# Low halves of the normalised rows and of the last stage's weights: VectorE's fused two-tile instruction in place of the plain subtraction

## The chip, the cores and the metric

The kernel runs on all 8 cores of one Trainium2 chip. The cores don't talk to each other: each computes 128 of the 1024 output rows and recomputes whatever else of its sequence it needs. The time is the device time of the slowest core in microseconds (us). A core has five engines that run side by side: TensorE (PE in the profile; its weight loads are PEld), VectorE (DVE), ScalarE (ACT), GpSimd (POOL) and SyncE (SP), which starts the DMAs.

## What is computed

Two layers with adaptive layer norm on `x` of shape 2 x 512 x 512, in float32. Layer 0 is attention of 32 heads (plain and latent keys and values) and a mixture of three experts; layer 1 is attention and a gated MLP of width 1376. Cut to what matters:

```python
def layernorm(x): return (x - mean(x)) / sqrt(var(x) + 1e-5)

h = layernorm(x) * (1 + ca) + sa          # layer 0
x = x + ga * attention_0(h)               # rotary q, k; plain + latent heads
h = layernorm(x) * (1 + cb) + sb
x = x + gb * experts(h)                   # 3 experts, top 2
h = layernorm(x) * (1 + ca) + sa          # layer 1
x = x + ga * attention_1(h)
h = layernorm(x) * (1 + cb) + sb
x = x + gb * ((silu(h @ Wg.T) * (h @ Wu.T)) @ Wd.T)
```

`sa, ca, ga, sb, cb, gb` are a small product `silu(c) @ wmod` for each layer.

## The kernel before

TensorE multiplies in a reduced float32 format (`fp32r`), so each matrix is held as a high half (the value rounded to that format) and a low half (the value less its high half), and `mm3` (L59 to L64) adds three products: low by high, high by low, high by high. The high half is a copy by ScalarE, the low half a subtraction of two tiles by VectorE or GpSimd. `hi_done`, `hi_step` and the like are the semaphores that hand a high half to the engine that subtracts; `lo_done`, `pool_lo` and `vector_lo` hand the low half to TensorE.

There are four stages, one after another, each with an instruction stream per engine written out by hand in the order in which it runs: `latent_attention` (0 to about 815 us), `experts` (to about 915 us), `own_attention` (to about 1080 us) and `gated_mlp` (the last 42 us). Each begins with a layer norm (class `Norm`). In it TensorE transposes the normalised rows into four banks of 128 features (`c` = 0 to 3), VectorE (L202) or ScalarE (L213) scales each bank into `h`, ScalarE copies it to `hT.hi` (L217), and VectorE subtracts, in `Norm.low` (L190 to L194): `hT.lo = h - hT.hi`. TensorE waits for `lo_done[c]` before its first products. The tiles are 128 x 512 in the first three stages and 128 x 128 in the last. In the first norm VectorE also computes the modulation there, with `tensor_tensor_reduce` on two SBUF tiles (L654).

At the same time ScalarE and GpSimd split the stage's weights (`split_low`: L469, L971, L1339). In `gated_mlp` the split of the weights is shared: 24 pieces of gate and up weights (three column cuts of 512, 512 and 352) and 11 pieces of the down weights. ScalarE makes the high half of each (`high`, L1712); the low half of piece `n` is made by GpSimd where `by_pool[n]` is true (14 pieces) and by VectorE otherwise (21 pieces), both in `low(eng, n, done)` at L1691 to L1694. TensorE takes the pieces in order, and ScalarE may be at most 8 pieces ahead of it.

`tensor_tensor_reduce` is what the diff calls the fused two-tile instruction: it writes `(a op0 b) * scale` and keeps a running `op1` over the row. The program holds it as two instructions: the pass over the tiles (`CUSTOM_DVE_ANT_0` in the profile, `ISA` with two outputs in the program's order) and a read of the running result into one column (`DVE_READ_ACCUMULATOR2_ANT`, `ISA` with one output), which also carries the increment of the semaphore. The attention stages use it for the masked scores and their row maxima (L673).

Of the kernel before, what the change touches and what calls it, by code (L numbers as in the profile page):

```python
# [17 lines left out]
F32 = mybir.dt.float32  # L18
F32R = mybir.dt.float32r
ACT = mybir.ActivationFunctionType  # L20
ALU = mybir.AluOpType
# [3 lines left out]
P = 128  # L25
D = 512
B, S = 2, 512
NC = D // P
# [9 lines left out]
LOWEST = -3e38  # L38
# [28 lines left out]
class Split:  # L67


    def __init__(self, hi, lo):  # L70
        self.hi, self.lo = hi, lo
# [38 lines left out]
        eng.wait_ge(sem, n)  # L110


def keep_busy(pe, bank, ident, times):


    for _ in range(times):
        pe.transpose(bank[:, 0:P], ident[:], ident[:])


class Norm:  # L120
# [4 lines left out]
    def __init__(self, sc, name, x, ps, ident, shift, scale, hT, tiles):  # L125
        self.x, self.ps, self.ident = x, ps, ident
        self.shift, self.scale, self.hT, self.tiles = shift, scale, hT, tiles
        self.x_n = self.h = None
        self.stats, self.mean_var = sc.sb(name + "_stats", [P, tiles, 6]), sc.sb(name + "_mean_var", [P, tiles, 2])
        self.offset, self.std, self.rstd = (sc.sb(f"{name}_{n}", [P, tiles, 1]) for n in ("offset", "std", "rstd"))  # L130
        self.eps = sc.sb(name + "_eps", [P, 1])
        self.stats_done, self.mean_done, self.eps_done, self.std_done, self.rstd_done, self.offset_done = (
            sc.sem(f"{name}_{n}") for n in ("stats_done", "mean_done", "eps_done", "std_done", "rstd_done", "offset_done"))
        self.turned, self.hi_done = sc.sem(name + "_turned"), sc.sem(name + "_hi_done")
        self.xn_done = [sc.sem(f"{name}_xn_done{t}") for t in range(tiles)]
        self.h_done = [sc.sem(f"{name}_h_done{c}") for c in range(NC)]
        self.lo_done = [sc.sem(f"{name}_lo_done{c}") for c in range(NC)]
# [52 lines left out]
    def low(self, dve, c):  # L190
        dve.wait_ge(self.h_done[c], 1)
        dve.wait_ge(self.hi_done, c + 1)
        dve.tensor_tensor(self.hT.lo[:, c], self.h[:, c], self.hT.hi[:, c].bitcast(F32),
                          ALU.subtract).then_inc(self.lo_done[c], 1)  # L194

    def vector(self, dve, before=lambda c: None, lag=1):

# [22 lines left out]
def latent_attention(nc, a, ident, modT, gates, hT, acc, x, ps_wide, ring, norm, next_norm, prefetch):  # L220
# [85 lines left out]
    with Scope(nc, "a0") as sc:  # L306
# [467 lines left out]
        def _(pe):  # L774
# [93 lines left out]
            pe.wait_ge(ident_in, 16)  # L868
            norm.rows_tensor(pe)
            keep_busy(pe, ps_t[:, 0], ident, 18)  # L870
            project(("lq", 0, 0))
            for s in STEPS:
                scores(s)
                if s < U:
                    transposes(s - 1, 0)
                out_product(s - LAG, 0)
                out_product(s - LAG, 1)
                output(s - 2)
                if s >= U:
                    transposes(s - 1, 0)  # L880
                out_product(s - LAG, 2)
                out_product(s - LAG, 3)
                transposes(s - 1, 1)
                if s == 1:
                    keep_busy(pe, ps_o, ident, 24)
                transposes(s - 1, 2)
                for item in items(s):
                    if s == 0 and item[0] == "q":
                        keep_busy(pe, ps_o, ident, 14)
                    project(item)  # L890
# [355 lines left out]
def own_attention(nc, a, ident, modT, gates, hT, acc, x, ps_wide, ring, raw_in, norm, x_own, wide_weights, w_in):  # L1246
# [15 lines left out]
    with Scope(nc, "a1") as sc:  # L1262
# [52 lines left out]
        with nc.Block() as block:  # L1315
# [114 lines left out]
            def _(dve):  # L1430
# [46 lines left out]
                for g in range(-1, GROUPS):  # L1477
                    if g + 1 < GROUPS:
                        if g >= 0:
                            copy(("q", g + 1), q_rows)  # L1480
                        low(("k", g + 1))
                        if g < 0:
                            copy(("q", g + 1), q_rows)
                            copy(("vT", g + 1), vT)
                    if g >= 0:
                        for pc in range(PARTS):
                            pT_low(g, pc)
                    if g + 1 < GROUPS:
                        low(("qT", g + 1))
                        if g >= 0:  # L1490
                            copy(("vT", g + 1), vT)
                        maxima(g + 1, 0)
                        maxima(g + 1, 1)
                        probabilities(g + 1, 0)
                        probabilities(g + 1, 1)
                    if g >= 0:
                        dve.wait_ge(o_hi, g + 1)
                        dve.tensor_tensor(heads_first(oT.lo[:]), tiles_first(ps_o), heads_first(oT.hi[:]).bitcast(F32),
                                          ALU.subtract).then_inc(o_lo, 1)
                    if g + 1 < GROUPS:  # L1500
                        low(("v", g + 1))
# [111 lines left out]
def gated_mlp(nc, a, ident, modT, gates, ps_wide, hT, x_own, wide_weights, w_in, out, y_out):  # L1613
# [5 lines left out]
    pieces = [(w, i, c) for i in range(len(CUTS)) for w in ("g", "u") for c in range(NC)] + [("d", 0, f) for f in range(FC)]  # L1619
# [4 lines left out]
    by_pool = [n < POOL_FIRST and n != EARLY or n % 3 == 2 for n in range(len(pieces))]  # L1624
# [4 lines left out]
    with Scope(nc, "mlp") as sc:  # L1629
# [3 lines left out]
        x_n, h, h_split = sc.sb("x_n", [P, 2, D]), sc.sb("h", [P, NC, P]), sc.split("h_split", [P, NC, P])  # L1633
        gate, act_rows = sc.sb("gate", [P, FF]), sc.sb("act_rows", [P, FF])
        aT = sc.split("aT", [P, FC, P])
        y = sc.sb("y", [P, D])
        ps_g, ps_y = sc.ps("ps_g", [P, 3, 512]), sc.ps("ps_y", [P, 512])
        ps_u, ps_t = ps_wide[:, 0:3], ps_wide[:, 3]
        down_in = [sc.sem(f"down_in{i}") for i in range(2)]
# [7 lines left out]
        def rows_of(f):  # L1647
            return min(P, FF - f * P)

        def source(n):  # L1650
            w, i, c = pieces[n]
            return wd[0:rows_of(c), c, :] if w == "d" else weights[w, i][:, c, :]

        def split_piece(n):

            w, i, c = pieces[n]
            rows, columns = (rows_of(c), D) if w == "d" else (P, CUTS[i][1] - CUTS[i][0])
            half = hT if n % SLOTS < NC else more
            return half[0:rows, n % NC, 0:columns]
# [16 lines left out]
        with nc.Block() as block:  # L1676
# [14 lines left out]
            def low(eng, n, done):  # L1691
                hi, lo = split_piece(n)
                eng.wait_ge(hi_step, n + 1)
                eng.tensor_tensor(lo, source(n), hi.bitcast(F32), ALU.subtract).then_inc(done, 1)  # L1694

            @block.gpsimd
            def _(pool):
                for n in range(len(pieces)):
                    if by_pool[n]:
                        low(pool, n, pool_lo)  # L1700
# [40 lines left out]
            def _(dve):  # L1741
                norm.rows_vector(dve, lambda t: None)
                low(dve, EARLY, vector_lo)
                norm.vector(dve)

# [14 lines left out]
                for n in range(before_turns):  # L1760
                    for i in range(len(CUTS)):
                        if n == cut_end[i] + AHEAD:
                            product(i)
                            if i >= 1:
                                low_turn(i - 1)
                    if not by_pool[n] and n != EARLY:
                        low(dve, n, vector_lo)
# [139 lines left out]
```

## Time and profile before

| what | value |
|---|---|
| three timed runs | 1126.67, 1135.9, 1224.77 us (median 1135.9) |
| the profiled execution, its own time | 1124.36 us |
| its span on the slowest core (core 7) | 1122.1 us |
| spans of the 8 cores | 1114.8 to 1122.1 us |
| mean granted TensorE clock of the cores | 0.973 to 0.978 |
| TensorE matmul busy | 1041.7 us (93%) |
| VectorE busy | 816.5 us (73%) |
| GpSimd busy | 657.0 us (59%) |

The span runs from the first to the last instruction of a core; 2.3 us lie around it. All times below are of core 7 in that one execution. A duration in the profile runs from an instruction's start to its end; instructions of one engine can overlap by some hundredths of a microsecond.

### The profile page before, as it was taken

The numbers are of one execution on the slowest core, as the hardware profiler recorded it, in microseconds if no ns is written. First come the engines' busy times: TensorE is split into PE (matmuls) and PEld (weight loads), VectorE is DVE, ScalarE is ACT, GpSimd is POOL, SyncE is SP. The second block draws the span as 40 slices with busy tenths as digits, with TensorE's granted clock in tenths as the row PEclk, the third lists the DMA queues.
The fourth block names the chain that finished last, engine by engine and source line by source line (L and its number), as shares of the span: only waits on it lengthen the run. The fifth ranks groups of instructions, "written<-read, shape, count | busy, mean of one in ns | idle before, by whom it ended". The sixth has DMA issues, their size and how long they took to land. (4 is left out here: it accounts for less than half of the span.)

```text
span 1122.1 us, 17603 instructions; the slowest of 8 cores (1114.8 to 1122.1 us)
## 1 busy us (share of the span) xinstructions
PE 1041.7 (93%) x5437; PEld 874.1 (78%) x5437; DVE 816.5 (73%) x1828; ACT 670.8 (60%) x1550; POOL 657.0 (59%) x511
## 2 busy tenths in 40 slices
PE   3989999999989999999998999999888878999987
PEld 2778888888878888888887888888666666888765
DVE  5358877877887887888688677868859754555557
ACT  4557755765755675576475566746367226667454
POOL 3656845764664585467467556737366507686353
PEclk8999999999999999999999999999998899999989
DMA  9211422242141223213221212211142025665561
GB/s 248 64 29 57 96 65 76 56 115 66 39 122 39 76 66 105 66 50 111 76 57 57 57 39 57 67 40 37 38 133 76 19 75 143 158 160 151 149 191 56
DMA packets 76810, 94.86 MB, mean 85 GB/s; under 512 B 5712, under 2 KB 40528, under 8 KB 76720
## 3 DMA queue, kind: packets, MB, share of 16 engines
q1 hardware_dynamic: 76720, 93.75, 30.0%
q8 instruction: 45, 0.74, 0.3%
q14 instruction: 45, 0.37, 0.1%
HBM read 93.21 MB, written 0.26 MB: 83 GB/s over the span
## 5 line engine op out<-in xcount | busy, mean ns | idle before, releaser
L551 ACT ACTIVATE a_prob<-a_prob,a_neg 128x384 f32<-128x384 f32 (+3 forms) x256 | 141.4, 555 | 174.5 <-DVE a_neg L680 174.5
L481 POOL TENSOR_TENSOR a_rope<-a_rope,a_sin 128x512 f32<-128x512 f32 x72 | 92.8, 1289 | 213.0 <-ACT a_rope L532 213.0
L715 DVE SCALAR_TENSOR_TENSOR all_acc<-a_ps_x,a_inv,all_acc 128x512 f32<-128x512 f32 x236 | 176.4, 747 | 21.1 <-PE a_ps_x L64 3.0
L673 DVE CUSTOM_DVE_ANT_0 a_prob<-wide_ps_wide,a_mask 128x384 f32<-128x384 f32 (+3 forms) x256 | 112.6, 485 | 47.1 <-PE wide_ps_wide L64 47.0
L62 PE MATMUL a_ps_x<-a_wo_lo,a_oT_hi 128*128 128x512 f32 x256 | 112.2, 438 | 13.2 <-DVE a_rope L623 8.9
L697 DVE TENSOR_TENSOR a_pT_lo<-a_ps_t,a_pT_hi 128x384 fp32r<-128x384 f32 (+1 forms) x192 | 109.1, 596 | 11.2 <-ACT a_pT_hi L560 5.6
L484 POOL TENSOR_TENSOR a_rope<-a_rope 128x512 f32<-128x512 f32 x72 | 94.4, 1311 | 13.8 <-DVE a_rope L623 3.1
L64 PE MATMUL a_ps_x<-a_wo_hi,a_oT_hi 128*128 128x512 f32 x256 | 100.6, 393 | 0.0
L63 PE MATMUL a_ps_x<-a_wo_hi,a_oT_lo 128*128 128x512 f32 x256 | 100.4, 392 | 0.0
L469 POOL TENSOR_TENSOR a_wo_lo<-wide_ring,a_wo_hi 128x512 fp32r<-128x512 f32 x65 | 84.5, 1300 | 24.4 <-ACT a_wo_hi L524 24.4
L843 PE MATMUL a_ps_t<-all_ident,a_prob 128*128 128x128 f32 x640 | 91.1, 273 | 3.4 <-DVE a_pT_lo L697 3.4
L560 ACT ACTIVATE a_pT_hi<-a_ps_t 128x384 fp32r<-128x384 f32 (+1 forms) x192 | 91.7, 512 | 1.2 <-PE a_ps_t L843 1.1
L843 PEld LDWEIGHTS a_ps_t<-all_ident,a_prob 128*128 128x128 f32 x640 | 75.0, 141 | 12.2 <-issue 3.8
L531 ACT ACTIVATE a_rope<-a_ps_x 64x512 f32<-64x512 f32 x72 | 42.8, 595 | 53.1 <-PE a_ps_x L64 52.0
L62 PEld LDWEIGHTS a_ps_x<-a_wo_lo,a_oT_hi 128*128 128x128 f32 x256 | 48.5, 189 | 29.3 <-issue 22.5
L623 DVE TENSOR_TENSOR a_rope<-a_ps_x,a_cos 128x512 f32<-128x512 f32 x72 | 49.6, 688 | 29.2 <-ACT a_rope L532 29.2
L971 POOL TENSOR_TENSOR moe_w_lo<-wide_ring,moe_w_hi 128x512 fp32r<-128x512 f32 x24 | 34.6, 1464 | 46.3 <-ACT moe_w_hi L994 46.3
L490 POOL TENSOR_TENSOR a_lkT_lo<-a_rope,a_lkT_hi 128x512 fp32r<-128x512 f32 x32 | 41.2, 1289 | 31.2 <-ACT a_lkT_hi L540 31.2
L64 PEld LDWEIGHTS a_ps_x<-a_wo_hi,a_oT_hi 128*128 128x128 f32 x256 | 48.2, 188 | 11.4
L62 PE MATMUL wide_ps_wide<-a_kT_lo,a_qT_hi 128*128 128x384 f32 (+3 forms) x160 | 53.7, 335 | 3.4 <-DVE a_qT_lo L1437 3.4
L490 POOL TENSOR_TENSOR a_qT_lo<-a_rope,a_qT_hi 128x512 fp32r<-128x512 f32 x32 | 41.2, 1288 | 25.6 <-ACT a_qT_hi L540 25.6
L634 DVE TENSOR_TENSOR a_lv_lo<-a_ps_x,a_lv_hi 128x512 fp32r<-128x512 f32 x32 | 22.0, 692 | 46.6 <-ACT a_lv_hi L543 46.6
(355 smaller groups left out, 3304.2 us busy)
## 6 DMA issues: line engine op xcount, KB each, us to landing
wide_ring<-in_L_attn_w_q SPq DMA_DIRECT2D x64, 256.0 KB, 3.4
wide_ring<-in_L_attn_w_o SPq DMA_DIRECT2D x64, 256.0 KB, 2.7
all_x<-in_L_wmod SPq DMA_DIRECT2D x11, 1024.0 KB, 6.4
wide_ring<-in_L_attn_w_lv SPq DMA_DIRECT2D x32, 256.0 KB, 3.1
wide_ring<-in_L_attn_w_lo SPq DMA_DIRECT2D x32, 256.0 KB, 2.7
wide_ring<-in_L_ffn_w SPq DMA_DIRECT2D x24, 256.0 KB, 3.0
wide_ring<-in_L_attn_w_k SPq DMA_DIRECT2D x16, 256.0 KB, 2.9
wide_ring<-in_L_attn_w_v SPq DMA_DIRECT2D x16, 256.0 KB, 3.1
```

The source lines that it names most:

```text
L62: pe.matmul(out, ah, bl, start=start, stop=False, skip_group_check=True)
L63: pe.matmul(out, al, bh, start=False, stop=False, skip_group_check=True)
L64: return pe.matmul(out, ah, bh, start=False, stop=stop, skip_group_check=True)
L469: pool.tensor_tensor(lo, raw[:, n % RAW, :], hi.bitcast(F32), ALU.subtract).then_inc(split_done, 1)
L481: pool.tensor_tensor(swapped[:, n % 2], swapped[:, n % 2], k["sin"][:], ALU.mult).then_inc(sin_done, 1)
L484: pool.tensor_tensor(turned[:, n % 2], turned[:, n % 2], swapped[:, n % 2], ALU.add).then_inc(rot_done, 1)
L551: act.activation(row, row, ACT.Exp, bias=neg[:, u % 2, i:i + 1], scale=SCALE, accum_out=total[:, u % 4, i:i + 1]).then_inc(exp_done, 1)
L560: act.activation(pT.hi[:, part], ps_t[:, (3 * u + pc) % 2, 0:part.stop - part.start], ACT.Copy).then_inc(pT_hi, 1)
L673: dve.tensor_tensor_reduce(prob[:, u % 2, SCORE_AT[i]:SCORE_AT[i] + (i + 1) * P], ps_s[:, bank, at:at + (i + 1) * P], k["mask"][:, S - (i ...
L697: dve.tensor_tensor(pT.lo[:, part], ps_t[:, (3 * u + pc) % 2, 0:part.stop - part.start], pT.hi[:, part].bitcast(F32), ALU.subtract).then_i ...
L715: dve.scalar_tensor_tensor(total_to[:, t, :], bank_of(item), inv[:, u % 4, t:t + 1], total_to[:, t, :], ALU.mult, ALU.add).then_inc(bank_f ...
L843: last = pe.transpose(ps_t[:, n % 2, at:at + P], prob[:, u % 2, SCORE_AT[i] + j * P:SCORE_AT[i] + (j + 1) * P], ident[:])
```

## The change

A helper `subtract` issues `tensor_tensor_reduce` with `subtract` and `max`, scale 1.0 and start value -3e38. It writes the same difference as before and, besides, the row's largest difference into a column of a new tile `largest`, which nothing reads. `Norm.low` uses it for all four norms, and `gated_mlp`'s `low` for the pieces that VectorE takes. GpSimd's pieces keep the plain subtraction.

```diff
+def subtract(dve, out, a, b, largest):
+
+    return dve.tensor_tensor_reduce(out, a, b, 1.0, LOWEST, ALU.subtract, ALU.max, largest)
...
-        self.eps = sc.sb(name + "_eps", [P, 1])
+        self.eps, self.largest = sc.sb(name + "_eps", [P, 1]), sc.sb(name + "_largest", [P, NC])
...
     def low(self, dve, c):
         dve.wait_ge(self.h_done[c], 1)
         dve.wait_ge(self.hi_done, c + 1)
-        dve.tensor_tensor(self.hT.lo[:, c], self.h[:, c], self.hT.hi[:, c].bitcast(F32),
-                          ALU.subtract).then_inc(self.lo_done[c], 1)
+        subtract(dve, self.hT.lo[:, c], self.h[:, c], self.hT.hi[:, c].bitcast(F32), self.largest[:, c:c + 1]).then_inc(
+            self.lo_done[c], 1)
...
-        y = sc.sb("y", [P, D])
+        y, largest = sc.sb("y", [P, D]), sc.sb("largest", [P, len(pieces)])
...
             def low(eng, n, done):
                 hi, lo = split_piece(n)
                 eng.wait_ge(hi_step, n + 1)
-                eng.tensor_tensor(lo, source(n), hi.bitcast(F32), ALU.subtract).then_inc(done, 1)
+                if by_pool[n]:
+                    eng.tensor_tensor(lo, source(n), hi.bitcast(F32), ALU.subtract).then_inc(done, 1)
+                else:
+                    subtract(eng, lo, source(n), hi.bitcast(F32), largest[0:lo.shape[0], n:n + 1]).then_inc(done, 1)
```

VectorE's instructions in the first norm, before (`a_prob` is `h` there, `all_modT` the modulation's result, `wide_hT_lo` the low half):

```order
L654 ISA all_modT 128x1
L202 TENSOR_SCALAR a_prob<-wide_ps_wide,all_modT 128x512
L193 TENSOR_TENSOR wide_hT_lo<-a_prob,wide_hT_hi 128x512
L654 ISA a_prob,all_modT<-all_x,a_silu_c 128x512
L654 ISA all_modT 128x1
L193 TENSOR_TENSOR wide_hT_lo<-a_prob,wide_hT_hi 128x512 x2
```

The same place now:

```order
L659 ISA all_modT 128x1
L207 TENSOR_SCALAR a_prob<-wide_ps_wide,all_modT 128x512
L115 ISA wide_hT_lo,wide_a_largest<-a_prob,wide_hT_hi 128x512
L115 ISA wide_a_largest 128x1
L659 ISA a_prob,all_modT<-all_x,a_silu_c 128x512
L659 ISA all_modT 128x1
L115 ISA wide_hT_lo,wide_a_largest<-a_prob,wide_hT_hi 128x512
L115 ISA wide_a_largest 128x1
L115 ISA wide_hT_lo,wide_a_largest<-a_prob,wide_hT_hi 128x512
L115 ISA wide_a_largest 128x1
```

Nothing has changed places; each subtraction has become a pass and a read behind it. VectorE in the last stage, the second column cut and the first pieces of the third, before (`mlp_act_rows` is the product of gate and up):

```order
L1750 TENSOR_TENSOR mlp_act_rows<-mlp_gate,wide_ps_wide 128x512
L1694 TENSOR_TENSOR mlp_more_lo<-last_wu,mlp_more_hi 128x512 x3
L1694 TENSOR_TENSOR wide_hT_lo<-mlp_wg,wide_hT_hi 128x352 x3
L1750 TENSOR_TENSOR mlp_act_rows<-mlp_gate,wide_ps_wide 128x512
L1757 TENSOR_TENSOR mlp_aT_lo<-mlp_ps_g,mlp_aT_hi 128x512
```

The same place now, up to the first piece of the third cut:

```order
L1758 TENSOR_TENSOR mlp_act_rows<-mlp_gate,wide_ps_wide 128x512
L115 ISA mlp_more_lo,mlp_largest<-last_wu,mlp_more_hi 128x512
L115 ISA mlp_largest 128x1
L115 ISA mlp_more_lo,mlp_largest<-last_wu,mlp_more_hi 128x512
L115 ISA mlp_largest 128x1
L115 ISA mlp_more_lo,mlp_largest<-last_wu,mlp_more_hi 128x512
L115 ISA mlp_largest 128x1
L115 ISA wide_hT_lo,mlp_largest<-mlp_wg,wide_hT_hi 128x352
L115 ISA mlp_largest 128x1
```

Here too each subtraction is a pass and a read, in the old order, and the product (L1750, now L1758) stands where it stood.

## Rows read from the trace of the kernel before

**Rows 1.** The page's first part: busy us, share of the span, instructions.

```profile
PE 1041.7 (93%) x5437; PEld 874.1 (78%) x5437; DVE 816.5 (73%) x1828; ACT 670.8 (60%) x1550; POOL 657.0 (59%) x511
```

**Rows 2.** The chain that ended last, last 42 us, shares by line.

```profile
by line: DVE mlp_more_lo L1694 21.2%; DVE wide_hT_lo L1694 12.7%; issue 7.9%; ACT mlp_more_hi L1712 6.0%; PE mlp_ps_y L62 4.5%; PE mlp_ps_y L64 3.8%; PE mlp_ps_y L63 3.8%; ACT L170 3.1%; DVE mlp_h L202 2.7%; DVE mlp_act_rows L1750 2.6%; ACT
```

**Rows 3.** The same chain in order: start us, us, what.

```profile
1089.91 2.54 DVE mlp_more_lo L1694 x2
1092.45 1.92 DVE wide_hT_lo L1694 x2
1096.46 2.77 DVE mlp_more_lo L1694 x2
```

**Rows 4.** VectorE's two-tile instructions by form: busy us, mean ns; idle, releaser.

```profile
L193 DVE TENSOR_TENSOR wide_hT_lo<-a_prob,wide_hT_hi 128x512 fp32r<-128x512 f32 x8 | 9.1, 1153 | 1.9 <-ACT wide_hT_hi L217 1.9
L193 DVE TENSOR_TENSOR wide_hT_lo<-moe_h,wide_hT_hi 128x512 fp32r<-128x512 f32 x4 | 5.1, 1288 | 1.0 <-ACT wide_hT_hi L217 1.0
L1694 DVE TENSOR_TENSOR wide_hT_lo<-last_wg,wide_hT_hi 128x512 fp32r<-128x512 f32 x2 | 3.5, 1784 | 0.0
L1694 DVE TENSOR_TENSOR wide_hT_lo<-mlp_wg,wide_hT_hi 128x352 fp32r<-128x352 f32 x3 | 1.4, 516 | 0.0
L722 DVE TENSOR_TENSOR all_x<-all_x,all_acc 128x512 f32<-128x512 f32 x4 | 2.5, 684 | 0.0
L654 DVE CUSTOM_DVE_ANT_0 a_prob<-all_acc,a_silu_c 128x512 f32<-128x512 f32 x4 | 2.5, 688 | 0.4 <-DMA all_acc<-in_L_wmod 0.4
```

**Rows 5.** VectorE's busy us in a stretch, L193 then L1694 alone (x instructions).

```profile
0.00:1122.00 1122.00, 16.25 (x16) 0.98 0.30 85
...
1080.00:1122.00 42.00, 21.70 (x21) 0.90 0.35 108
```

**Rows 6.** TensorE's waits, 1080 to 1122 us: total us, times, longest.

```profile
PE mlp_ps_g L62 <- DVE mlp_h_split_lo L193: 1.1, 1, 1.1
PE wide_ps_wide L62 <- DVE mlp_more_lo L1694: 1.1, 3, 0.4
```

**Rows 7.** VectorE's timeline, first modulation products, GpSimd idle: start us, us.

```profile
14.52 0.08 DVE L654 DVE_READ_ACCUMULATOR2_ANT all_modT<- 128x1 f32 x1
14.52 0.69 DVE L654 CUSTOM_DVE_ANT_0 a_prob<-all_acc,a_silu_c 128x512 f32<-128x512 f32 x1
15.13 0.69 DVE L654 CUSTOM_DVE_ANT_0 a_prob<-all_acc,a_silu_c 128x512 f32<-128x512 f32 x1
```

**Rows 8.** VectorE's timeline: four plain two-tile additions, GpSimd idle.

```profile
802.19 2.49 DVE L722 TENSOR_TENSOR all_x<-all_x,all_acc 128x512 f32<-128x512 f32 x4
```

**Rows 9.** VectorE's timeline: a read of the accumulator, then a plain instruction.

```profile
62.22 0.08 DVE L673 DVE_READ_ACCUMULATOR2_ANT a_mx<- 128x1 f32 x1
62.22 0.69 DVE L623 TENSOR_TENSOR a_rope<-a_ps_x,a_cos 128x512 f32<-128x512 f32 x1
```

**Rows 10.** VectorE's timeline, 20.9 to 26.6 us, GpSimd busy.

```profile
21.42 1.76 DVE L654 CUSTOM_DVE_ANT_0 a_prob<-all_x,a_silu_c 128x512 f32<-128x512 f32 x1
23.11 0.08 DVE L654 DVE_READ_ACCUMULATOR2_ANT all_modT<- 128x1 f32 x1
23.22 0.81 DVE L202 TENSOR_SCALAR a_prob<-wide_ps_wide,all_modT 128x512 f32<-128x512 f32 x1
...
26.57 1.63 DVE L193 TENSOR_TENSOR wide_hT_lo<-a_prob,wide_hT_hi 128x512 fp32r<-128x512 f32 x1
```

**Rows 11.** GpSimd's timeline over the same stretch.

```profile
20.90 1.73 POOL L469 TENSOR_TENSOR a_wq_lo<-wide_ring,a_wq_hi 128x512 fp32r<-128x512 f32 x1
22.59 1.71 POOL L469 TENSOR_TENSOR a_wk_lo<-wide_ring,a_wk_hi 128x512 fp32r<-128x512 f32 x1
25.94 1.71 POOL L469 TENSOR_TENSOR a_wlk_lo<-wide_ring,a_wlk_hi 128x512 fp32r<-128x512 f32 x1
```

**Rows 12.** VectorE's timeline: four scaled additions of two SBUF tiles.

```profile
881.78 2.74 DVE L1139 SCALAR_TENSOR_TENSOR all_x<-moe_b,moe_weight,all_x 128x512 f32<-128x512 f32 x4
```

## The prediction

> **What bounds the kernel now.** I read the busy shares first [rows 1]. TensorE is busy for 1041.7 of 1122.1 us, and VectorE for 816.5: over most of the span VectorE has slack, and an instruction added there costs time only where TensorE waits for it. So I looked for the places where the changed instructions stand. There are 37 of them: 16 in `Norm.low` and 21 in the last stage's `low` (x16 and x21) [rows 5]. Twelve stand at the start of the first three stages, where TensorE has nothing else to do than to wait for the next low half; the other 25 are in the last 42 us.
>
> The last stage is where they matter most. The chain of work that ended last, cut to 1080 to 1122 us, gives L1694 on VectorE 21.2% and 12.7% [rows 2], which is 0.339 x 42 = 14.2 us, in stretches of one or two pieces that run straight on [rows 3]. TensorE waits there for low halves, though not for long: 1.1 us in one wait for `mlp_h_split_lo` and 1.1 us in three for `mlp_more_lo` [rows 6]. So the reader is to see this: about two thirds of the 21.7 us that VectorE spends in L1694 [rows 5] are on the path, and whatever one subtraction costs more or less there comes back in the end at about two thirds.
>
> The second thing to see is that these subtractions are slow for a reason other than their work. The same form takes 1784 ns in one place (`last_wg`) [rows 4], and a plain addition of two SBUF tiles of that size takes 684 ns where GpSimd is idle (L722) [rows 4]. In the timeline the slow ones start inside an instruction of GpSimd and end a fixed time behind it: L193 at 26.57 us takes 1.63 us and ends at 28.20 [rows 10]; GpSimd's piece ran from 25.94 to 27.65 [rows 11]. The difference 28.20 - 27.65 = 0.55 us is the pass itself. So a two-tile instruction of VectorE waits until GpSimd's instruction is over. The excess over 684 ns in the norms is 8 x (1.153 - 0.684) + 4 x (1.288 - 0.684) = 6.2 us [rows 4]. In L1694 16 pieces are 512 wide and 5 are 352 wide, so the free time would be 16 x 0.684 + 5 x 0.516 = 13.5 us against 21.7 [rows 4, 5], an excess of 8.2 us. These 14.4 us are what a different instruction could win or lose; its own arithmetic is the smaller matter.
>
> **The change part by part.**
>
> The pass. The nearest rows are those of the first modulation products (L654): the same fused instruction, both inputs float32 in SBUF, 128 x 512, GpSimd idle. They take 688 ns on average, against 684 for the plain one [rows 4]. They start every 0.61 us, at 14.52 and 15.13 [rows 7]; four plain ones take 2.49 us in all [rows 8], so those start every (2.49 - 0.684) / 3 = 0.60 us. The pass therefore costs 0.00 to 0.01 us more. That L654 multiplies and sums, and L673 adds and takes the maximum, while the new form subtracts and takes the maximum, is a gap that no row closes; I take the L654 price, since L654's sources lie where the new form's do.
>
> The read. It takes 0.08 us on the list, but it starts together with the next instruction of VectorE: at 14.52 with the next pass [rows 7], and at 62.22 with a plain two-tile multiplication that doesn't need its result [rows 9]. So it takes no time of its own, and the 37 reads add 37 x 0.00. The other end of the bound is the place where the next instruction waits for the read's semaphore: the read starts at 23.11 and L202 at 23.22, 0.11 us later [rows 10]. Nothing waits on VectorE for the new reads, since `largest` is read by nobody, so I take the lower end; the upper end is 37 x 0.11 = 4.1 us.
>
> The hand-off. The increment for TensorE now rides on the read. The pass at 14.52 ends at 14.52 + 0.69 = 15.21 us; its read starts with the next pass at 15.13 and takes 0.08, so it ends at 15.21 too [rows 7]: the low half is announced when the pass ends, or 0.01 us later. What is queued behind it on VectorE is the next piece, which is not held up. Who waits for it is TensorE, in the norms and at the pieces of rows 3.
>
> The waits. The order of instructions is the same in both programs, and the waits for the high half are on the pass instead of on the subtraction. GpSimd's and ScalarE's lists don't change. The new columns are a few bytes per partition.
>
> The wait for GpSimd. The fused form is held up just as the plain one is: L654 at 21.42 takes 1.76 us and ends at 23.18, 0.55 us behind GpSimd's piece that ended at 20.90 + 1.73 = 22.63 [rows 10, 11]. That is the same 0.55 us as for the plain form. GpSimd's next piece, which started at 22.59, takes 1.71 us there, and the one beside the plain form at 25.94 takes 1.71 too [rows 11]. So neither engine gets anything back, and the 14.4 us of excess stay.
>
> The Trainium skill, in "Vector Engine (DVE) Microarchitecture Reference", section 7 ("Points that are easy to get wrong"), says that a scalar-tensor-tensor instruction (the family with an accumulator command) runs at half throughput when both sources are in SBUF and not bf16. By this rule a 512-wide pass would need another 0.54 us (worked out with the last rival), and the sum would be some 17 us instead of some tenths. Here the trace disagrees: four scaled additions with both tensors float32 in SBUF take 2.74 us in all [rows 12], about 0.67 from start to start, and the fused form takes 0.61 [rows 7].
>
> Sum: 37 x 0.01 us for the pass and 37 x 0.00 for the reads is 0.4 us on VectorE, and the hand-offs are of the same size, not added to it. Two thirds lie on the path: +0.3 us. Bounds of the sum: 0 and 37 x 0.01 + 4.1 = 4.5 us.
>
> The profiled execution took 1124.4 us, 1122.1 of them its span. The forecast on that basis is 1124.7 us. The median of the runs shown, 1135.9, stands 1.0% above it, and the lowest, 1126.7, only 0.2%. On the median's basis the forecast is 1136.2. I name 1129, between the two and nearer to the two executions that agree.
>
> **Rivals.**
>
> *The new form doesn't wait for GpSimd.* Then up to 14.4 us of excess go on VectorE: two thirds of 8.2 us in the last stage, 5.5, and in the norms about half of the 6.2, 3.1, since GpSimd's own pieces of the first weights would be late next. That is 8.6 us: 1115.8. Against it: rows 10 and 11, where the fused form waits in the same way as the plain one, on the same two kinds of source. Only the different operation speaks for it. Chance 0.03.
>
> *The read stands alone.* If a pass that writes `fp32r` or the subtracting form had to be finished before its read starts, each would add 0.11 us as in rows 10: 37 x 0.11 = 4.1 us, at most all on the path: 1128.5 to 1129.2. Against it: rows 7 and 9. Chance 0.08.
>
> *The new form needs two cycles for an element* (the other side). The pass is 0.61 us from start to start at 512 columns; the 352-wide form takes 516 ns and the 512-wide 684 [rows 4], so 160 columns cost 0.168 us and 512 columns 0.54. Twice that is 12 x 0.54 in the wide norms, 4 x 0.13 in the narrow one, 16 x 0.54 and 5 x 0.37 in L1694: 6.5 + 0.5 + 8.6 + 1.9 = 17.5 us on VectorE, and up to all of it on the path: 1141.9, or 1.6%. The Trainium skill's rule above gives the same case. It is slower by 2% once GpSimd's pieces, which wait for VectorE's in turn, are pushed out by 5 us more, as they would be where the two alternate [rows 10, 11]: 1147. Against it: L654 and L1139 run at full rate on two SBUF tiles [rows 4, 12]. Chance 0.03.
>
> **How the numbers follow.** Forecast 0.86, the three rivals 0.03, 0.08 and 0.03. The range is to hold the forecast on either basis (1124.7 and 1136.2) and the reads that stand alone on either (1129.2 and 1140.7), with the spread of a run around them: the cores differ by 0.65% among themselves, so I go 0.5% below 1124.7 and 0.2% above 1140.7. That is 1119 to 1143. A difference under 2% is about what a measurement of this kernel can't tell from no change. Faster by over 2% would need 22 us, more than the whole excess: 0.01, for what I haven't thought of. Slower by over 2% is the worse half of the last rival and some unknown: 0.03. Within 2%: 0.96.
>
> **What the profile of the changed kernel would show.** If I am right: L115 on VectorE has 37 passes and 37 reads of 0.08 us; a 512-wide pass takes 0.68 to 0.70 us with GpSimd idle, and 1.3 to 1.8 us inside a GpSimd instruction, ending 0.55 us behind it; the read starts with the next instruction; the last 42 us keep their length to half a microsecond. The pass is wrong if the shortest 512-wide one takes over 0.75 us. The read is wrong if the pass behind it starts at the read's end or later. The wait for GpSimd is wrong if a pass that starts inside a GpSimd instruction takes 0.69 us all the same. What would make the whole forecast wrong is something that no row bears on: above all a price of the subtracting form itself.

## The result and the profile after

The changed kernel takes 1132.78 us at the median of 20 runs, the kernel before beside it 1131.29 (20 runs). The ratio is 1.0048 with a 95% interval of 1.0025 to 1.0072: 2.8 to 8.1 us slower. That is within the 2% that counts as no change, but it is a change, and the forecast was +0.3 us. The profiled execution took 1132.77 us; its slowest core is core 1 with 1130.5 us. The slowest executions are left out of the ratios, but some in which two to four cores had a mean granted clock of about 0.95 instead of 0.97 to 0.98 are in them, and since these take about 10 us longer, I give beside the ratios of the experiments the times of those executions alone in which every core had 0.965 or more, and read the numbers of a trace from such cores. For the changed kernel these are 1129.9 to 1134.0 us (16 of the 20), and for the kernel before, as it was timed beside the first experiments, 1122.1 to 1127.7 (15 of 31).

The page's first part (core 1; [rows 1] is of core 7) answers to [rows 1]: 37 more instructions on VectorE, which is busy for 0.9 us less, and TensorE busy for 6.3 us more with the same 5437 instructions.

```profile
PE 1048.0 (93%) x5437; PEld 876.2 (78%) x5437; DVE 815.6 (72%) x1865; ACT 670.6 (59%) x1550; POOL 655.6 (58%) x511
```

I read the changed instructions first. VectorE's groups at L115, by form, answer to [rows 4] (busy us, mean ns; idle, releaser):

```profile
L115 DVE CUSTOM_DVE_ANT_0 wide_hT_lo<-a_prob,wide_hT_hi 128x512 fp32r<-128x512 f32 x8 | 9.8, 1247 | 5.5 <-ACT wide_hT_hi L222 5.5
L115 DVE CUSTOM_DVE_ANT_0 wide_hT_lo<-moe_h,wide_hT_hi 128x512 fp32r<-128x512 f32 x4 | 5.1, 1284 | 1.1 <-ACT wide_hT_hi L222 1.1
L115 DVE CUSTOM_DVE_ANT_0 wide_hT_lo<-last_wg,wide_hT_hi 128x512 fp32r<-128x512 f32 x2 | 3.5, 1774 | 0.0
L115 DVE CUSTOM_DVE_ANT_0 wide_hT_lo<-mlp_wg,wide_hT_hi 128x352 fp32r<-128x352 f32 x3 | 1.4, 514 | 0.0
L115 DVE DVE_READ_ACCUMULATOR2_ANT mlp_largest<- 128x1 f32 x20 | 1.5, 76 | 0.0
L727 DVE TENSOR_TENSOR all_x<-all_x,all_acc 128x512 f32<-128x512 f32 x4 | 2.5, 683 | 0.0
```

1774 ns against 1784, 514 against 516, 1284 against 1288: the fused form costs what the plain one did. The durations of the 37 passes sum to 39.0 to 40.1 us on the eight cores, those of the 37 subtractions to 39.4 to 40.4.

VectorE's timeline in the first norm answers to [rows 10], and GpSimd's beside it to [rows 11]:

```profile
27.02 1.29 DVE L115 CUSTOM_DVE_ANT_0 wide_hT_lo<-a_prob,wide_hT_hi 128x512 fp32r<-128x512 f32 x1
28.24 0.08 DVE L115 DVE_READ_ACCUMULATOR2_ANT wide_a_largest<- 128x1 f32 x1
28.24 0.68 DVE L659 CUSTOM_DVE_ANT_0 a_prob<-all_x,a_silu_c 128x512 f32<-128x512 f32 x1
...
28.97 1.65 DVE L115 CUSTOM_DVE_ANT_0 wide_hT_lo<-a_prob,wide_hT_hi 128x512 fp32r<-128x512 f32 x1
30.55 0.08 DVE L115 DVE_READ_ACCUMULATOR2_ANT wide_a_largest<- 128x1 f32 x1
30.55 0.69 DVE L115 CUSTOM_DVE_ANT_0 wide_hT_lo<-a_prob,wide_hT_hi 128x512 fp32r<-128x512 f32 x1
```

```profile
28.42 1.65 POOL L474 TENSOR_TENSOR a_wlk_lo<-wide_ring,a_wlk_hi 128x512 fp32r<-128x512 f32 x1 [0.66 <-ACT a_wlk_hi L529]
```

The pass at 28.97 ends at 30.62, which is 0.55 us behind GpSimd's piece (28.42 + 1.65 = 30.07). The next pass and the read start together at 30.55, and that pass, with GpSimd idle, takes 0.69 us.

The chain of the last 42 us answers to [rows 2, 3], and TensorE's waits there to [rows 6]. L115 holds 35.5% of the stretch on this core, 33.9% before, and the waits are 1.2 and 1.1 us against 1.1 and 1.1:

```profile
by line: DVE mlp_more_lo L115 21.5%; DVE wide_hT_lo L115 14.0%; issue 6.6%; ACT mlp_more_hi L1720 6.0%; PE mlp_ps_y L62 4.5%; PE mlp_ps_y L64 3.9%; PE mlp_ps_y L63 3.8%; ACT L175 3.1%; ACT wide_hT_hi L1720 2.5%; DVE mlp_act_rows L1758 2.5%;
```

```profile
PE wide_ps_wide L62 <- DVE mlp_largest L115: 1.2, 3, 0.4
PE mlp_ps_g L62 <- DVE mlp_norm_largest L115: 1.1, 1, 1.1
```

From the first statistics of the last norm to the end of the span it takes 41.2 us at the median of the cores, in both kernels. So the loss isn't where the instructions were changed. I marked the same points in both traces on every core and took medians: the first wide product of TensorE comes at 21.8 us in both and the first masked score at 50.2 in both, but the statistics of the next norm, at the end of the first attention stage, are done at 820.3 instead of 814.5. From the first masked score of the first unit of that stage to that of the 64th it takes 741.2 us instead of 736.5. Not one instruction in between is changed. The extra time comes back every eight units: from the first score of unit 8 to that of unit 11 it takes 43.41 us instead of 42.97, and the six stretches that stand at the same place behind it (units 16 to 18 and so on) grow by 0.35 to 0.49. These are the units with most products of `hT`; units without any keep their time to 0.02 us, but for the two named below.

One other thing moves the time of this stage. Near 75, 315 and 605 us the granted clock falls to one half (1.2 GHz) for 3.4 or 6.8 us, in both kernels, but not on every core each time: 3.4 to 17.1 us in all in the kernel before, 6.8 to 10.2 in the changed one. One of these stretches costs its unit 1.2 to 2.4 us. Without units 2, 23 and 47, in which they fall (23 and 47 have no product of `hT`), and taking each other unit on its quickest core, the stage grows by 4.1 us. So the 4.7 us hold some 0.6 of the clock.

TensorE's own rows say what grew. These are the products of `hT` with weights on core 7 (L62 and L64: count, duration in ns as least/median/most, first and last start), before:

```profile
L62 PE MATMUL a_ps_x<-wide_hT_lo,a_wq_hi x128: 389/389/628, 34.2 to 768.0; 128*128 128x512 f32 x128
L64 PE MATMUL a_ps_x<-wide_hT_hi,a_wq_hi x128: 389/389/628, 34.6 to 768.4; 128*128 128x512 f32 x128
L64 PE MATMUL a_ps_x<-a_wlv_hi,wide_hT_hi x128: 387/389/398, 42.4 to 746.9; 128*128 128x512 f32 x128
```

and after, on the same core:

```profile
L62 PE MATMUL a_ps_x<-wide_hT_lo,a_wq_hi x128: 391/398/628, 34.9 to 773.5; 128*128 128x512 f32 x128
L64 PE MATMUL a_ps_x<-wide_hT_hi,a_wq_hi x128: 391/397/628, 35.4 to 774.0; 128*128 128x512 f32 x128
L64 PE MATMUL a_ps_x<-a_wlv_hi,wide_hT_hi x128: 388/394/418, 43.3 to 752.3; 128*128 128x512 f32 x128
```

The median product of 512 columns is 5 to 9 ns longer; nothing else is waited for, and outside the short stretches the granted clock is full. From the start of one to the start of the next, which is what TensorE pays, the median went from 227 to 234 or 235 ns for `wq` and from 227 to 231 to 235 for `wlv`. The products of `wo` and those of the scores, whose two operands both moved, kept theirs to within 6 ns (the first of each three with `wo` went from 284 to 280, which gives 0.5 us back); those of `pT` went down in some forms and up in others (512 columns, L63: 235 to 227; 256 columns, L62: 118 to 127 or 128), which sums to about nothing over a unit and is taken up under the experiments. By the means over all cores (starts under 300 ns apart), a core's 384 products with `wq` cost 2.2 us more, the 384 with `wlv` 1.8, the 96 with `wk` 0.6 and the 96 with `wv` 0.4: 5.0 us. Less what `wo` and the scores give back (0.5 and 0.2), that is 4.3, against the 4.1 found.

What the change did touch is the place of the tiles. The three wide norms each got a tile of 32 bytes per partition, `largest`, allocated between `hT` and the stage tiles. In the built programs `hT.hi` stands at byte 41728 of the partition in both, and every tile of the stages stands 96 bytes higher: `wq.hi` at 85600 instead of 85504.

### The profile page after: what moved, and what is told of

Read it like the earlier page. It is cut to its first block and busy times, and to the rows that moved or that the text cites. A ratio compares the mean times of both kernels' runs of the same rounds, so it can differ in the third digit from the quotient of the medians.

```text
span 1130.5 us, 17640 instructions; the slowest of 8 cores (1120.7 to 1130.5 us)
## 1 busy us (share of the span) xinstructions
PE 1048.0 (93%) x5437; PEld 876.2 (78%) x5437; DVE 815.6 (72%) x1865; ACT 670.6 (59%) x1550; POOL 655.6 (58%) x511
## 5 line engine op out<-in xcount | busy, mean ns | idle before, releaser
L678 DVE CUSTOM_DVE_ANT_0 a_prob<-wide_ps_wide,a_mask 128x384 f32<-128x384 f32 (+3 forms) x256 | 112.7, 485 | 50.2 <-PE wide_ps_wide L64 50.1
L62 PE MATMUL a_ps_x<-a_wo_lo,a_oT_hi 128*128 128x512 f32 x256 | 111.7, 436 | 12.7 <-DVE a_rope L628 8.6
L64 PE MATMUL a_ps_x<-a_wo_hi,a_oT_hi 128*128 128x512 f32 x256 | 100.9, 394 | 0.0
L63 PE MATMUL a_ps_x<-a_wo_hi,a_oT_lo 128*128 128x512 f32 x256 | 100.5, 393 | 0.0
L62 PEld LDWEIGHTS a_ps_x<-a_wo_lo,a_oT_hi 128*128 128x128 f32 x256 | 48.7, 190 | 28.9 <-issue 22.0
L495 POOL TENSOR_TENSOR a_lkT_lo<-a_rope,a_lkT_hi 128x512 fp32r<-128x512 f32 x32 | 41.2, 1288 | 31.2 <-ACT a_lkT_hi L545 31.2
L64 PEld LDWEIGHTS a_ps_x<-a_wo_hi,a_oT_hi 128*128 128x128 f32 x256 | 48.2, 188 | 10.9
L62 PE MATMUL wide_ps_wide<-a_kT_lo,a_qT_hi 128*128 128x384 f32 (+3 forms) x160 | 53.1, 332 | 2.6 <-DVE a_qT_lo L1442 2.6
```

What stands on the lines that cost most here:

```text
L62: pe.matmul(out, ah, bl, start=start, stop=False, skip_group_check=True)
L63: pe.matmul(out, al, bh, start=False, stop=False, skip_group_check=True)
L64: return pe.matmul(out, ah, bh, start=False, stop=stop, skip_group_check=True)
L678: dve.tensor_tensor_reduce(prob[:, u % 2, SCORE_AT[i]:SCORE_AT[i] + (i + 1) * P], ps_s[:, bank, at:at + (i + 1) * P], k["mask"][:, S - (i ...
```

## The experiments

Beside the times I give two numbers from each trace: the 63 units of the first attention stage (the quickest core and the median core; before 734.5 and 736.5 us, after 739.4 and 741.2), and the median from start to start of its products of `hT` and `wq` (L62/L63/L64; before 227/227/227 ns, after 235/234/235).

**One part at a time.** The layout alone: all the new tiles, and the plain subtraction.

```diff
-        subtract(dve, self.hT.lo[:, c], self.h[:, c], self.hT.hi[:, c].bitcast(F32), self.largest[:, c:c + 1]).then_inc(
-            self.lo_done[c], 1)
+        dve.tensor_tensor(self.hT.lo[:, c], self.h[:, c], self.hT.hi[:, c].bitcast(F32),
+                          ALU.subtract).then_inc(self.lo_done[c], 1)
```

> The kernel before with nothing but the new tiles of the change (four columns for each norm, 35 for the last stage), which nothing writes: every SBUF address is that of the changed kernel, every instruction that of the kernel before. Theory A (placement): the 5 us come from the tiles of the stages having moved up by 96 bytes per partition, while the normalised rows hT kept their place. Then this kernel is 5 us slower than before (ratio 1.004 to 1.006), TensorE's 512-column products of hT with wq start every 234 ns as in the changed kernel instead of every 227, and units 8 to 11 of the first attention stage take 0.5 us more on every core. Theory B (the fused instruction costs it, by its reads or by its longer VectorE program): ratio 1.000 and 227 ns. Theory C (drift between executions): ratio 1.000 and 227 ns, here and in the kernel with the fused instruction at the old addresses.

The instruction alone: all 37 fused instructions, with the new columns behind the last tile of each stage, so that no old tile moves.

```diff
-        self.eps, self.largest = sc.sb(name + "_eps", [P, 1]), sc.sb(name + "_largest", [P, NC])
+        self.eps = sc.sb(name + "_eps", [P, 1])
...
+        norm.largest = sc.sb("largest", [P, NC])
```

> The changed kernel with the new columns taken at the end of each stage's tiles, so that every tile that existed before has its old SBUF address. All 37 fused instructions stay. Theory A: the time of before within 0.1% (ratio 0.999 to 1.001), 227 ns from start to start for the products of hT with wq. Theory B: 5 us slower than before, ratio 1.005, and the loss inside the first attention stage.

| kernel | ratio to before | time with every core at 0.965 or more, us (executions) | 63 units (quickest, median core), us | `hT` and `wq`, ns |
|---|---|---|---|---|
| before | | 1122.1 to 1127.7 (15 of 31) | 734.5, 736.5 | 227/227/227 |
| layout alone | 1.0103 [1.0066, 1.0141] | 1129.1, 1131.2 (2 of 10) | 739.6, 741.3 | 235/234/235 |
| instruction alone | 1.0007 [0.9972, 1.0042] | 1123.1 to 1125.7 (5 of 12) | 734.6, 737.4 | 227/227/227 |

The layout alone was expected at a ratio of 1.004 to 1.006, and 1.0103 is more than the change in full has (1.0048). By the third column the layout alone is 5.2 us above the mean of the kernel before (1124.9), or 1.0047, though on two executions only. So its size is read from the traces.

The same group of rows on core 7, first of the layout alone, then of the instruction alone:

```profile
L62 PE MATMUL a_ps_x<-wide_hT_lo,a_wq_hi x128: 392/398/499, 33.6 to 772.0; 128*128 128x512 f32 x128
```

```profile
L62 PE MATMUL a_ps_x<-wide_hT_lo,a_wq_hi x128: 387/389/628, 33.3 to 767.6; 128*128 128x512 f32 x128
```

In the first attention stage the layout carries the whole loss and the instruction none. Over the whole span the median core ends at 1119.5 us in the kernel before, at 1125.4 with the layout alone and at 1126.7 in the changed kernel. The last 1.3 us are less than the cores of one kernel differ by (3.5 us or more), so no run shows whether they belong to the change.

**How far.** The kernel before with an unused tile of 32, 64 or 128 bytes between `hT` with the ring and the stage tiles (8, 16 or 32 elements):

```diff
             ring = ws.sb("ring", [P, RAW, D])
+            ws.sb("pad", [P, 8])
```

> The kernel before with one unused tile of 32 bytes per partition behind hT and the ring: all tiles behind it move by 32 bytes, so they stand at 32 modulo 64 as in the changed kernel (96 is 32 modulo 64). If the place modulo 64 bytes decides: as layout_only, 234 ns and +5 us. If any shift or the distance itself (96) decides: some other value.

> The same with an unused tile of 64 bytes: all tiles behind hT stay at 0 modulo 64. If the place modulo 64 bytes decides: the time of before (ratio 1.000) and 227 ns. If any move of the tiles against hT costs, or the place modulo 128 decides: slower, with more than 227 ns.

> The kernel before with an unused tile of 128 bytes per partition behind hT and the ring. Shifts of 32, 64 and 96 bytes have each slowed the products of hT with wq from 227 to 232-235 ns (median from start to start) and the time by 4 to 7 us. Theory A1 (what counts is the distance between the two tiles modulo 128 bytes): 227 ns, 737 us for the 63 units of the first attention stage, ratio 1.000. Theory A2 (any distance but the old one, or a larger modulus such as 256): 231 ns or more, 740 us or more, ratio about 1.005.

| moved by | ratio to before | time with every core at 0.965 or more, us (executions) | 63 units, us | `hT` and `wq`, ns |
|---|---|---|---|---|
| 32 | 1.0083 [1.0041, 1.0125] | 1131.3 (1 of 10) | 739.6, 741.3 | 235/232/235 |
| 64 | 1.0064 [1.0025, 1.0104] | 1127.0 to 1130.8 (5 of 12) | 738.8, 739.5 | 234/233/233 |
| 128 | 1.0029 [0.9974, 1.0085] | 1128.4 to 1132.2 (7 of 12) | 739.3, 740.8 | 232/231/232 |

All three are slow in the stage. So it isn't that a tile has to begin at a multiple of 64 or 128 bytes. For 128 the timed ratio alone can't be told from 1; the stage and the products can, and so can the executions with every core at 0.965 or more (the kernel before had 1123.2 to 1125.4 us in four beside it).

**Place or distance.** The unused tile, 96 bytes, put elsewhere: just ahead of `hT` (so `hT`, the ring and the stage tiles all stand 96 higher), at the very front (everything does), or behind `wq` (only `wlv`, `wlk`, `wo` and what follows do).

```diff
+            ws.sb("pad", [P, 24])
             hT = ws.split("hT", [P, NC, S])
```

> The kernel before with an unused tile of 96 bytes ahead of hT: hT, the ring and all tiles of the stages move together, and x, acc and the identity keep their place. Theory R (the distance between the two tiles that TensorE reads decides): 227 ns for hT with wq and 737 us for the 63 units, as before, though all of them stand at 32 modulo 64. Theory S (each tile's own place decides, that is 32 modulo 64 is slow): 232 to 235 ns, 741 us.

> The same 96 bytes ahead of every tile of the kernel, x, acc and the identity too. Theory R: 227 ns and 737 us again, and the other products as before too (the value products of pT and v at 231 and 235 ns). Theory S: 232 to 235 ns, 741 us.

```diff
         wk, wv, wq = sc.split("wk", [P, NC, HD]), sc.split("wv", [P, NC, HD]), sc.split("wq", [P, QS, NC, HD])
+        sc.sb("pad", [P, 24])
```

> The kernel before with 96 unused bytes between wq and wlv in the first attention stage only: hT, wk, wv and wq keep their places, wlv, wo, k, q, v, pT and the rest of that stage move up, and no tile of the later stages moves. Theory A by pairs: hT with wq stays at 227 ns, hT with wlv goes to 231-235 ns, the later stages keep their length, and about half of the loss of the first stage (2 of 5 us) is there. If wq slows too, it is not the pair but the layout as a whole; if wlv stays at 227, the distance to hT isn't it.

Moved together, the products are back at 227/227/227 ns and the stage at 734.2 and 735.6 us (all from `hT` on) and 734.6 and 737.1 (everything); their one execution each took 1125.84 and 1127.36 us. The forms of `pT` tell these two kernels apart: with `hT` and all behind it moved they are those of the changed kernel (227 and 127 ns), with everything moved, `ident` too, those of the kernel before (235 and 118). The products of `pT` follow transposes that stream `ident`, the only tile of TensorE's in this stage that keeps its place in the one and moves in the other. This points to a distance there too, that to the tile of the instruction ahead; no run moves `ident` alone. Behind `wq`, the products with `wq` stay at 227 to 228 ns and those with `wlv` go to 231, 232 and 237, as in the layout alone; the stage takes 736.5 and 737.8. These rows of the last kernel, core 7, show both in one trace:

```profile
L62 PE MATMUL a_ps_x<-wide_hT_lo,a_wq_hi x128: 387/389/501, 34.3 to 769.1; 128*128 128x512 f32 x128
...
L63 PE MATMUL a_ps_x<-a_wlv_hi,wide_hT_lo x128: 388/394/405, 42.2 to 747.7; 128*128 128x512 f32 x128
```

So for the products of `hT` it isn't the place of the tiles that counts but how far the two tiles of a product are apart. On the quickest core the stage is 2.0 us longer with only `wlv` moved off, and 4.9 with all four weights, about 1 us of which is the clock: that core has one more of the short stretches at half the clock.

**Which distances.** The old distance from `hT.hi` to `wq.hi`, 85504 - 41728 = 43776 bytes, is 171 x 256. Two runs ask whether that is the reason. In one the ring stands ahead of `hT`, which makes the distance 31488, or 123 x 256.

```diff
-            hT = ws.split("hT", [P, NC, S])
             ring = ws.sb("ring", [P, RAW, D])
+            hT = ws.split("hT", [P, NC, S])
```

> The kernel before with plain subtractions; the ring is put ahead of hT, which brings hT 12288 bytes nearer to wq and wlv (31488 in place of 43776 for wq). Nothing else moves. If what counts is whether the distance is a multiple of 256 (43776 is, 31488 is too, and 43872 of the changed kernel isn't): 227 ns, 63 units in 735 to 738 us, 1123 to 1131 us. If only particular distances are good, or if it is the distance itself and 43776 was a lucky one: 231 to 235 ns, 740 to 742 us, 1128 to 1133 us.

227/227/227 ns. On cores 2 and 3, whose mean granted clock was 0.976 and 0.975 as in the kernel before, the 63 units took 735.1 and 737.0 us, as there. The other six had 0.947 to 0.952, and the execution as a whole, its only one, took 1140.76 us, which is above both forecasts and decides nothing.

The other is a program of nothing but such products.

```diff
+        def weights(k):
+            at = (43776 - 1024 + 32 * k) // 4
+            return both[:, at:at + 2 * 2048].rearrange("p (h c n) -> p h c n", h=2, c=16)
...
+                for k in range(96):
+                    w = weights(k)
+                    keep_busy(pe, ps_m, ident, 1)
+                    for r in range(2):
+                        for c in range(NC):
+                            mm3(pe, ps[:, k % 2, :], (w[:, 0, 4 * r + c], w[:, 1, 4 * r + c]),
+                                (moving[:, 0, c], moving[:, 1, c]), r == 0 and c == 0, r == 1 and c == NC - 1)
```

> A program of its own: it leaves out the whole computation and runs only 96 groups of 24 products of 512 columns in the order of the kernel (high by low, low by high, high by high), from a moving tile laid like hT and a held tile laid like wq, whose distance is 42752 bytes in the first group and 32 bytes more in each next one; a 128-column transpose stands between groups. If the spacing depends on the distance: the median from start to start moves between about 227 and 235 ns from group to group, 227 at group 32 (43776), 234 to 235 at 33 to 36 (+32 to +128), and again 227 at multiples of 256 if that is the rule (groups 0, 8, 16, ...). If it depends on something else of the kernel (what other engines read and write at that time): one value in all groups.

TensorE's timeline on core 2 (start us, duration us) has these rows in the group at 43744, 22 products from the first to the last one shown, and in the next group, at 43776, 17 products:

```profile
202.95 0.39 PE L64 MATMUL probe_ps<-probe_both 128*128 128x512 f32 x1
...
207.85 0.40 PE L64 MATMUL probe_ps<-probe_both 128*128 128x512 f32 x1
...
208.66 0.40 PE L64 MATMUL probe_ps<-probe_both 128*128 128x512 f32 x1
...
212.32 0.39 PE L62 MATMUL probe_ps<-probe_both 128*128 128x512 f32 x1
```

That is (207.85 - 202.95) / 21 = 0.233 us from start to start in the one and (212.32 - 208.66) / 16 = 0.229 in the other; the medians are 234 and 227 ns. The 96 groups, by the remainder of the distance by 256, on the four cores whose mean granted clock was 0.999 to 1.000 (cores 2, 3, 6, 7; 12 groups for each remainder, median of the medians):

| remainder | 0 | 32 | 64 | 96 | 128 | 160 | 192 | 224 |
|---|---|---|---|---|---|---|---|---|
| ns from start to start | 227 | 235 | 235 | 234 | 232 | 232 | 229 | 234 |

The pattern repeats twelve times, within 2 ns in nearly every group (on cores 2 and 7 the first group at 32 gave 232, at 128 237 and at 160 234). No other engine does anything in that program meanwhile. The values at 32, 96 and 128 are those that `wq` had in the kernels with these shifts, but for 3 ns in one of three forms at 32; at 64 the kernel had 1 to 2 ns less.

The table also has a direction, which the kernels bear out. The remainder is that of the held tile's address less the streamed one's. For `wq`, which is held while `hT` is streamed, a shift of the weights by 32, 64, 96 or 128 bytes is that remainder. `wlv` is streamed while `hT` is held, so there the same shifts are remainders of 224, 192, 160 and 128, for which the table has 234, 229, 232 and 232. The medians of `wlv` were 234/234/233, 231/229/231, 231/232/235 and 232/232/232.

**The change in full, with the distance kept.** All fused instructions and columns, but the wide norms' columns stand ahead of `hT`.

```diff
+            largest = [ws.sb(f"{name}_largest", [P, NC]) for name in ("a0", "moe", "a1")]
             hT = ws.split("hT", [P, NC, S])
```

> The changed kernel in full, with every fused instruction and every new column; only the columns of the three wide norms stand ahead of hT, so that hT, the ring and every stage tile lie 96 bytes higher and hT and wq keep the distance of the kernel before (43776 bytes). Theory A2 (the distance between the tile that TensorE streams and the one it holds is the whole loss, the fused form costs nothing): 512-column products of hT and wq 227 ns from start to start, first attention stage 735 to 738 us for its 63 units, ratio to the kernel before 0.997 to 1.002, lowest time near 1123 us. Rival B (the fused form costs something of its own beside the layout): ratio 1.003 to 1.005 although the products stand at 227 ns.

227/227/227 ns; 734.0 and 735.2 us for the stage; the cores' median end is 1119.5 us, as in the kernel before. The timed runs give no ratio: one execution of seven had every core at 0.965 or more, 1126.08 us, beside 1124.1 to 1127.2 for the kernel before (7 of 11). What shows the stage restored is the trace. Rival B would need 3.4 to 5.6 us more than the kernel before; against it stand that one execution and the five of the instruction alone. The row on core 7:

```profile
L62 PE MATMUL a_ps_x<-wide_hT_lo,a_wq_hi x128: 389/389/499, 36.2 to 767.2; 128*128 128x512 f32 x128
```

**Does it hold elsewhere?** In the experts' stage `aT` and `w2` lie 128 bytes off a multiple of 256 in the kernel before as well.

```diff
+        sc.sb("pad", [P, 32])
         aT = sc.split("aT", [P, E, FT, S])
```

> The kernel before with one change in the experts' stage: 128 unused bytes ahead of aT, so that aT (held) and w2 (streamed) of the down products lie a multiple of 256 bytes apart; they lie 128 bytes off it in the kernel before, and their 144 products of 512 columns on a core go 232 ns from start to start, the value that the probe gives for 128 bytes off. If the remainder of the distance by 256 decides in other stages too: 227 ns, and the experts' stage shorter by 144 x 5 ns = 0.7 us (98.6 to 98.8 us from its first to its last product, 99.4 before); ratio to the kernel before 0.999 to 1.000, which the timed runs can't tell from 1. If the rule holds only for products of hT or if the 232 ns have another cause: 232 ns and no change of the stage.

The products went from 232/232/232 to 227/227/227 ns. On core 7, before and then with the 128 bytes:

```profile
L64 PE MATMUL moe_ps_out<-moe_w_hi,moe_aT_hi x48: 390/396/632, 871.6 to 916.8; 128*128 128x512 f32 x48
```

```profile
L64 PE MATMUL moe_ps_out<-moe_w_hi,moe_aT_hi x48: 388/389/632, 874.5 to 919.8; 128*128 128x512 f32 x48
```

From the first product of `hT` in this stage to the last transpose of the next norm it took 98.5 us before at the median core and 96.4 here. That is more than the 0.7 us the products explain, but the cores differ by 4 to 6 us in this stage, so only the products count as shown. The ratio is 1.0015 [0.9965, 1.0066]: 0.7 us can't be seen in the time, and the kernel before has not been beaten.

## Why the prediction was wrong

- **The pass, +0.00 to 0.01 us: right.** 676 to 693 ns where GpSimd is idle and the tile 512 wide; 514 for 352. The Trainium skill's rule for scalar-tensor-tensor instructions ("Vector Engine (DVE) Microarchitecture Reference", section 7), half throughput with two SBUF sources that aren't bf16, doesn't show here either: neither the subtracting form's 0.69 us nor the scaled addition's row [rows 12] leaves room for 0.54 us more.
- **The read, 0.00: right.** At 30.55 it starts with the next pass. The rival that had it stand alone forecast +4.1 us, which is close to what was measured, and would have been taken for confirmed by the total alone. The timeline excludes it, and the instruction alone, 1.0007 and 1123.1 to 1125.7 us, agrees.
- **The hand-off and the wait for GpSimd: right.** The last 42 us kept their length, and the pass still ends 0.55 us behind GpSimd.
- **The waits: the step that failed is its last sentence, "The new columns are a few bytes per partition".** It stood for a cost of nothing without a row or a bound. The columns of the three wide norms are 96 bytes together, and they cost 4 to 5 us in the first stage: they moved the weights by 96 bytes against `hT`, 43776 to 43872, and 960 products of 512 columns there went from about 227 ns to 231 to 237 each. The addresses were to be had from the program built beforehand. A hint of the price was in the trace of before: the experts' down products, 128 bytes off a multiple of 256, stood at 232 ns there and those of `hT` at 227, and 960 x 5 ns is 4.8 us. What was missing is the reason to connect the two.
- **The sum, +0.3 us, bounds 0 to 4.5:** the terms in it were right, and the term that made the difference wasn't in it. The range, 1119 to 1143, is wide enough to hold the measured time, which is no merit of the sum. The closing sentence sought the unknown in "a price of the subtracting form itself", on VectorE; it was on TensorE.
- **Beyond the first stage** the same products are slower too: those of `hT` and the experts' first weights went from 227 to 234 or 235 ns (144 a core: about 1 us), and in the second attention stage those with `wk` from 227 to 233 to 235. From its first product of `hT` to the last norm's statistics that stage took 155.2 us against 153.4 at the median core, with cores 2 to 4 us apart, while the experts' stage, 98.2 against 98.5, doesn't show its microsecond. The medians at the end differ by 7.2 us, the timed ratio says 2.8 to 8.1. How the part beyond the first stage divides between these products and the clock wasn't measured.

## What to carry to other kernels

An edit that adds a tile, however small and however idle, moves every tile allocated after it: compare the addresses of the two programs before costing an edit at its instructions alone. If a kernel is bound by TensorE, put new tiles where they don't change the distance between a product's two operands, and keep that distance at a multiple of 256 bytes where that is free; the gain shown here is up to 8 ns in 235, for `fp32r` products of 512 columns. When a time moves and the changed instructions didn't, mark the same points in both traces and find the stage first; a total that fits a rival's price proves nothing on its mechanism.

## What the runs showed of the hardware

The pace of TensorE depended on the distance in SBUF between the tile that it streams and the tile that it holds. For 512 columns of `fp32r` it was 227 ns at a multiple of 256 bytes and 229 to 235 at the other multiples of 32, up to 3.5%, with the pattern repeating every 256 bytes over 3 KB, and with all other engines idle. It isn't symmetric: the held tile 64 bytes above such a multiple gave 235, 64 below it 229. Moving everything by 96 bytes changed nothing (227). The Trainium skill, in "SBUF — State Buffer", "Operand start alignment", states that an operand may start at any multiple of its element size. Every tile here does, and all the kernels' products run; the runs show that starts which are equally allowed differ in pace.

Two things stay open. Why the distance counts wasn't tried: a weight load reads SBUF while the columns of the product ahead of it are streamed (in one microsecond of the program of products TensorE multiplies for 1.00 us and loads weights for 0.80), so the two reads could meet, and that the products behind the transposes changed with the place of `ident` fits it, but no run separates the load from the stream. And a multiple of 256 isn't sufficient: the second and third product of each three of `wo` and `oT` stand at 230 to 232 ns in the first stage of every kernel read, though their tiles are 368 x 256 bytes apart, and those of `hT` and `wv` at 227 to 233 ns in both attention stages of the kernel before, at a multiple too.
